# The opening of a graph network kernel: one block, half-column adjacency units, and the second batch prepared inside the first gates

**Trace summary.** How to read it: one execution, slowest core, us unless ns; L and a number is a source line. 1 busy time by engine, 2 the same in 40 slices (tenths; PEclk the granted TensorE clock), 3 DMA queues, 4 the chain that set the end, 5 groups by cost and what they waited for, 6 DMA issues and landing times. The chain is left out here.

```text
span 866.1 us, 12669 instructions
## 1 busy us (share of the span) xinstructions
PE 801.3 (93%) x3711; PEld 653.2 (75%) x3711; DVE 662.4 (76%) x1392; ACT 460.1 (53%) x722; POOL 291.3 (34%) x293
## 2 busy tenths in 40 slices
PE   4899999999999999999999999999999978887883
PEld 2688888887788888887888888888888867665662
DVE  5788767778976776888776778866666666899897
ACT  2444444486344445863444468544444327988872
POOL 5226000006870000089500001840000033788886
PEclk9899999999999999999999999999999967999997
DMA  9922223122612223134213221221001028464433
GB/s 304 331 93 86 68 90 108 68 92 68 206 67 91 98 78 115 61 97 157 91 67 109 91 96 55 91 68 37 18 18 36 0 74 230 141 180 142 121 91 92
DMA packets 73375, 89.29 MB, mean 103 GB/s; under 512 B 4404, under 2 KB 57094, under 8 KB 73350
## 3 DMA queue, kind: packets, MB, share of 16 engines
q1 hardware_dynamic: 68870, 76.51, 27.2%
q0 software_dynamic: 2880, 10.49, 4.0%
q10 hardware_dynamic: 1600, 2.00, 0.6%
HBM read 74.44 MB, written 14.55 MB: 103 GB/s over the span
## 5 line engine op out<-in xcount | busy, mean ns | idle before, releaser
L454 PE MATMUL ps_agg<-a_mat,nat_hi 128*128 128x512 f32 x640 | 251.2, 392 | 0.0
L454 PE MATMUL ps_agg<-a_mat,nat_lo 128*128 128x512 f32 x640 | 249.6, 390 | 0.0
L454 PEld LDWEIGHTS ps_agg<-a_mat,nat_hi 128*128 128x128 f32 x640 | 120.6, 188 | 24.9
L454 PEld LDWEIGHTS ps_agg<-a_mat,nat_lo 128*128 128x128 f32 x640 | 120.5, 188 | 24.8
L718 DVE SCALAR_TENSOR_TENSOR cand<-ps_hn,bias_hh,cand 128x512 f32<-128x512 f32 x80 | 60.0, 750 | 74.3 <-ACT cand L604 73.8
L635 ACT ACTIVATE hT_hi<-hT 128x512 fp32r<-128x512 f32 x64 | 40.5, 632 | 139.7 <-DVE hT L760 139.7
L391 POOL DMA_DIRECT2D x_dram<-xbuf x6 | 5.7, 943 | 317.9 <-DVE xbuf L684 317.9
L620 ACT ACTIVATE cand<-cand,bias_ih 128x512 f32<-128x512 f32 x80 | 58.0, 725 | 97.0 <-DVE cand L721 97.0
L604 ACT ACTIVATE cand<-ps_r,bias_rz 128x512 f32<-128x512 f32 x80 | 55.0, 688 | 81.8 <-PE ps_r L472 80.8
L768 DVE TENSOR_TENSOR hT_lo<-hT,hT_hi 128x512 fp32r<-128x512 f32 x64 | 48.1, 752 | 43.8 <-ACT hT_hi L635 43.8
L472 PE MATMUL ps_in<-agg_hi,w_cur 128*128 128x512 f32 x160 | 70.1, 438 | 0.0
(11 more groups left out here) (204 smaller groups left out, 1758.1 us busy)
## 6 DMA issues: line engine op xcount, KB each, us to landing
a_raw<-in_adj_dram SPq DMA_DIRECT2D x52, 512.0 KB, 3.3
w_cur<-wc_dram SPq DMA_DIRECT2D x38, 384.0 KB, 3.6
a_next<-in_adj_dram SPq DMA_DIRECT2D x12, 512.0 KB, 7.1
xn<-in_x_dram SPq DMA_DIRECT2D x8, 512.0 KB, 3.9
xbuf<-in_x_dram POOLq DMA_DIRECT2D x8, 512.0 KB, 4.3
z_in<-z_dram SPq DMA_DIRECT2D x8, 512.0 KB, 4.3
w_raw<-in_L_ffn_W_dram SPq DMA_DIRECT2D x32, 128.0 KB, 2.2
z_res<-z_dram SPq DMA_DIRECT2D x8, 512.0 KB, 4.6
```

The costliest lines, as they stand in the source:

```text
L454: mm = nc.tensor.matmul(ps_agg[h][:], part[lane][:, k, :], a_mat[lane][:, k, half(h)], start=(k == 0 and part is nat_hi), stop=(k == KB - ...
```

**Old kernel.**

| what | value |
|---|---|
| median of 3 runs | 868.23 us (867.84 to 869.65) |
| span of the profiled execution | 866.1 us |
| mean granted TensorE clock | 0.972 |
| TensorE matmul busy | 801.3 us, 93% |
| VectorE busy | 662.4 us, 76% |
| ScalarE busy | 460.1 us, 53% |
| GpSimd busy | 291.3 us, 34% |
| DMA moved | 89.29 MB, 103 GB/s on average |

**Computes.**

```python
x: (8, 1024, 128)   adj: (8, 1024, 1024), zeros and ones, all float32
h = layernorm(x)
A = (adj != 0)
for l in range(5):
    m = einsum('bnd,de->bne', h, weight[l])
    agg = einsum('bij,bid->bjd', A, m)
    gi, gh = agg @ w_ih.T + b_ih, h @ w_hh.T + b_hh      # r, z, n parts
    r, z = sigmoid(i_r + h_r), sigmoid(i_z + h_z)
    n = tanh(i_n + r * h_n)
    h = (1 - z) * n + z * h
x = x + h * mask
# then: layernorm, routing of each batch to 2 of 8 experts, gelu products, layernorm, residuals
```

**Patch.** The two blocks become one, with the PSUM of the second. The adjacency of both batches is cut into 16 units of 256 rows by 512 columns, ordered lane, column half, row group; ten buffers hold them, among them buffers that are not in use yet (`xbuf`, `z_nat`, `hT[1]`). Batch 0 is loaded and normalised in two halves. Batch 1 is loaded behind the fourth adjacency unit, its statistics are taken by VectorE, and ScalarE normalises it in the place of GpSimd. TensorE turns weights between aggregations and waits for each unit alone. The five weight products are spread over the opening; the last four are split by GpSimd and stored by the SP queue after the adjacency. The order on each engine up to the first loop is written out by hand. The loops behind it stay as they are.

```diff
-            rstd_first = sb("rstd_first", [P, KB])
-
-            a_first = [exact(a_next[:, 4 * r:4 * r + 4, :]).rearrange("p c n -> p (c n)") for r in range(4)] + [a_raw[:, r] for r in range(2)]
-            first_loaded = [sem(f"first_loaded{r}") for r in range(6)]
...
+            x_half_rstd = sb("x_half_rstd", [P, KB])
+            x1_rstd, x1_shift = sb("x1_rstd", [P, KB]), sb("x1_shift", [P, KB])
...
+            first_a = ([a_raw[:, r] for r in range(2)] + [exact(a_next[:, 4 * r:4 * r + 4, :]).rearrange("p c n -> p (c n)") for r in range(4)]
+                       + [xbuf[n][:].rearrange("p k d -> p (k d)") for n in range(2)] + [z_nat[:].rearrange("p k d -> p (k d)"), hT[1][:]])
+            FIRST = len(first_a)
+            FIRST_UNITS = 2 * KB
+
+            def first_tile(u):
+
+                return first_a[u if u < FIRST else 2 + (u - FIRST)]
+
+            def first_parts(u):
+
+                return u // KB, u // (KB // 2) % 2, u % (KB // 2)
...
-            def compare_first(c):
-
-                nc.vector.tensor_scalar(a_mat[c // KB][:, c % KB, :], a_first[c % 6], 0.0, None, ALU.not_equal).then_inc(a_compared, 1)
-
-
-            with ExitStack() as stage0:
-                sb0, ps0, sem = alloc_in(stage0, nc.sbuf_tensor), alloc_in(stage0, nc.psum_tensor), sem_in(stage0)
...
+            def compare_unit(vec, u, done_sem):
+
+                vec.wait_ge(first_loaded[u], 16)
+                lane, h, j = first_parts(u)
+                dst = a_mat[lane][:, 2 * j:2 * j + 2, h * HW:(h + 1) * HW]
+                src = first_tile(u).rearrange("p (k n) -> p k n", n=HW)
+                if u in POOL_UNITS:
+                    ins = vec.tensor_scalar(dst, src, 0.0, 0.0, ALU.is_equal, ALU.is_equal)
+                else:
+                    ins = vec.tensor_scalar(dst, src, 0.0, None, ALU.not_equal)
+                ins.then_inc(done_sem, 1)
...
+                ps_wc = [ps_agg[1], ps_agg[1], ps_agg[0], ps_agg[1], ps_hn]
...
-                    for c in range(CHUNKS - 2, CHUNKS):
-                        sp.wait_ge(a_compared, c - 5)
-                        sp.dma_start(a_first[c % 6], adj_rows[c * P:(c + 1) * P, :]).then_inc(first_loaded[c % 6], 16)
+                    for h in range(2):
+                        sp.dma_start(xn[0][:, hblocks(h), :], batch(x, 0)[:, hblocks(h), :]).then_inc(x_half_loaded[h], 16)
+                    for u in range(FIRST_UNITS):
+                        lane, h, j = first_parts(u)
+                        if u >= FIRST:
+                            wait_unit(sp, 2 + (u - FIRST))
+                        if u == HK:
+                            sp.dma_start(xn[1][:], batch(x, 1)).then_inc(x_second_loaded, 16)
+                        sp.dma_start(first_tile(u).rearrange("p (k n) -> p k n", n=HW),
+                                     adj[lane, 2 * j * P:(2 * j + 2) * P, half(h)].rearrange("(k p) n -> p k n", p=P)).then_inc(first_loaded[u], 16)
                     for dst, src in ((Wr_sb[:], Wr), (br_row[:], br.rearrange("(o e) -> o e", o=1)), (b1_sb[:], b1), (b2_sb[:], b2),
...
+                    sp.wait_ge(wc0_split, 1)
+                    sp.dma_start(wc_dram[0], exact(w_cur[0][:])).then_inc(wc_stored, 16)
+                    for n in range(1, LAYERS):
+                        sp.wait_ge(wc_split, n)
+                        sp.dma_start(wc_dram[n], wc_stage[n][:, :]).then_inc(wc_stored, 16)
...
+                    inverse_deviation(pool, mv1[0][:, 0:HK, :], x_half_rstd[:, 0:HK], first_stats, 1, first_rstd, 1, first_rstd)
+                    inverse_deviation(pool, mv1[0][:, HK:KB, :], x_half_rstd[:, HK:KB], stats_done, 1, norm_step, 1, norm_step)
+                    pool.wait_ge(wc0_split, 1)
+                    nc.gpsimd.tensor_copy(w_cur[1][:], exact(w_cur[0][:])).then_inc(w_cur_loaded[1], 16)
+                    inverse_deviation(pool, mv1[1], x1_rstd, stats_done, 2, norm_step, 3, norm_step)
+                    pool.wait_ge(norm_step, 4)
+                    nc.gpsimd.tensor_tensor(x1_shift[:], mv1[1][:, :, 0], x1_rstd[:], ALU.mult).then_inc(x1_scaled, 1)
+                    pool.wait_ge(x1_scaled, 1)
+                    nc.gpsimd.tensor_scalar(x1_shift[:], x1_shift[:], -1.0, None, ALU.mult).then_inc(x1_scaled, 1)
+                    for u in POOL_UNITS:
+                        compare_unit(pool, u, pool_compared)
+                    for n in range(1, LAYERS):
+                        pool.wait_ge(wc_raw, n)
+                        nc.gpsimd.tensor_copy(wc_stage[n][:, 0:G].bitcast(F32R), wc_stage[n][:, G:2 * G]).then_inc(wc_hi_done, 1)
+                        pool.wait_ge(wc_hi_done, n)
+                        nc.gpsimd.tensor_tensor(wc_stage[n][:, G:2 * G], wc_stage[n][:, G:2 * G], wc_stage[n][:, 0:G],
+                                                ALU.subtract).then_inc(wc_split, 1)
+                    pool.wait_ge(a_compared, FIRST_UNITS)
...
+                    def combine(n):
+                        nc.tensor.matmul(ps_wc[n][:, 0:G], w_T[:, n, :], w_ihT[:], start=True, stop=True).then_inc(wc_mm, 1)
+
+                    def aggregate_units(lane, h, nat_count, units):
+
+                        for j in units:
+                            if j == 0:
+                                pe.wait_ge(nat_ready, nat_count)
+                            if j == HK // 2:
+                                pe.wait_ge(nat_ready, nat_count + 1)
+                            wait_unit(pe, (2 * lane + h) * HK + j)
+                            for k in (2 * j, 2 * j + 1):
+                                for part in (nat_hi, nat_lo):
+                                    mm = nc.tensor.matmul(ps_agg[h][:], part[lane][:, k, :], a_mat[lane][:, k, half(h)],
+                                                          start=(k == 0 and part is nat_hi), stop=(k == KB - 1 and part is nat_lo))
+                            if j == HK - 1:
+                                mm.then_inc(agg_done, 1)
+
+                    pe.wait_ge(ident_ready, 1)
+                    pe.wait_ge(w_ih_loaded, 16)
+                    for g in range(3):
+                        tr = nc.tensor.transpose(ps_in[:, g * D:(g + 1) * D], w_ih_nat[:, g, :], ident[:])
+                    tr.then_inc(turned_on_pe, 1)
+                    pe.wait_ge(w_nat_loaded, 16)
+                    for n in range(LAYERS - 1):
+                        tr = nc.tensor.transpose(ps_r[:, n * D:(n + 1) * D], w_nat[:, n, :], ident[:])
+                    nc.tensor.transpose(ps_hn[:, 0:D], w_nat[:, LAYERS - 1, :], ident[:]).then_inc(turned_on_pe, 1)
+                    pe.wait_ge(x_normed, 1)
+                    x_to_features(0, 0)
+                    aggregate_units(0, 0, 1, range(0, 1))
+                    pe.wait_ge(w_turned, 3)
+                    combine(0)
+                    aggregate_units(0, 0, 1, range(1, HK // 2))
+                    pe.wait_ge(x_normed, 2)
+                    x_to_features(0, 1)
+                    pe.wait_ge(w_hh_loaded, 16)
+                    for g in range(3):
+                        tr = nc.tensor.transpose(ps_z[:, g * D:(g + 1) * D], w_hh_nat[:, g, :], ident[:])
+                    tr.then_inc(turned_on_pe, 1)
+                    pe.wait_ge(mask_loaded, 16)
+                    nc.tensor.transpose(ps_hn[:, 0:B * KB], mask_nat[:], ident[0:B * KB, 0:B * KB]).then_inc(mask_turned, 1)
+                    aggregate_units(0, 0, 1, range(HK // 2, HK))
+                    pe.wait_ge(mask_copied, 1)
+                    pe.wait_ge(hh_split, 1)
+
+                    def combine_first():
+                        pe.wait_ge(wc0_split, 1)
+                        combine(1)
+
+                    def combine_second():
+                        pe.wait_ge(agg_split, 1)
+                        combine(2)
+
+                    gates(0, 0, 0, True, lambda: None, combine_first)
+                    pe.wait_ge(wc_raw, 1)
+                    aggregate_units(0, 1, 1, range(HK))
+                    gates(1, 0, 1, False, lambda: None, combine_second)
+                    combine(3)
+                    pe.wait_ge(ln1_done[1], 1)
+                    pe.wait_ge(hT_ready[0], 2)
+                    pe.wait_ge(hT_hi_done[0], 4)
                     for h in range(2):
-                        x_to_features(0, h)
-                    pe.wait_ge(a_compared, KB)
-                    aggregate(0, 0, 1)
-                    aggregate(0, 1, None)
-                    slot(0, 0, 0, "head")
-                    slot(0, 0, 1, "head")
+                        x_to_features(1, h)
+                    pe.wait_ge(wc_raw, 2)
+                    aggregate_units(1, 0, 3, range(HK))
+                    pe.wait_ge(cand_done, 2)
+                    combine(4)
+                    pe.wait_ge(wc_raw, 3)
+                    aggregate_units(1, 1, 3, range(HK // 2))
+                    pe.wait_ge(hT_ready[1], 1)
+                    state_to_tokens(1, 1)
```

(181 more changed lines are left out.)

181 lines of the change are left out of this document (66 added, 115 removed).

**Outcome.** Change in run time: -0.57%.

| what | before | after |
|---|---|---|
| median of 4 runs each | 868.85 us (867.84 to 869.65) | 863.55 us (862.77 to 864.08) |
| span of the profiled execution | 866.1 us | 862.3 us |
| mean granted TensorE clock | 0.972 | 0.980 |
| TensorE matmul busy | 801.3 us | 798.5 us |

The ratio is 0.9943 with a 95% interval of 0.9931 to 0.9955, that is 5.0 us less (3.9 to 6.0). The forecast was 12 us less. The profiled executions differ by 3.8 us.

A forecast was written before the change was run, and what follows sets the result against it. The prediction took TensorE as saturated from the first aggregation to the last pair, so the opening only delays it. The opening's end moves from 52 to 40 us, about 12 us less: 868.2 to 856.0 us, range 852.5 to 860.5.

The forecast's parts named there:

- TensorE turns the first tokens at 8.5 us and aggregates at 10 us: Start of the opening: with half of x loaded first, first transposes at about 8.5 us, first aggregation at about 10 us.
- from there TensorE has 26 us of work, because the change leaves the work alone: Opening, from the first aggregation: TensorE's work stays 26 us, with transfers and VectorE among three others as long.
- VectorE's last comparison at 36 us, the awaited split at 40 to 41 us: Opening on VectorE: last comparison at 36 us, last aggregation's end at 37 to 38, next gates' split near 40 to 41.
- the split comes last in VectorE's order and gives back 2 to 3 us: End of the opening: TensorE wants the split at 38 us, VectorE has it near 40 to 41, losing 2 to 3.
- 37 to 38, 2 to 3 and 1 us: Opening's terms: last aggregation's end, loss to the late split, and possible semaphore delays in the hand-written order.
- behind the opening the shift arrives whole: Loops after the opening: unchanged, so the whole shift of about 12 us reaches the end, 868.2 to about 856 us.
- the clock as the way to slower: Opening: granted clock kept at 0.50 makes 26 us of work 52, time 878 us; chance of slower 0.03.

**Why the kernel is faster, and why by much less than 12 us.**

**Main cause of the gain.** The saturated run of TensorE starts sooner, at 13.96 us in place of 25.41 us, and takes longer, 34.14 us in place of 26.63 us. So it finished the opening's last aggregation at 48.10 us, against 52.04 us, and not at 37 to 38 us as forecast. Between 0.7 and 2.5 us of those 3.9 were left when the loop ran: a load released by TensorE came at 82.38, 80.62 and 81.38 us in three executions with the new opening, and at 83.09, 83.18, 82.54 and 83.55 us in four with the old one. The means differ by 1.6 us. With the weights loaded ahead of the adjacency the load came at 79.26 us, and with the next pair's tokens early as well at 78.27 us, with a ratio to the old kernel of 0.9910 (0.9887 to 0.9933). So the opening does carry through to the end, and what it is worth hangs on those two orders.

**The rest of the measured 5 us may not belong to the change.** In the profiled pair, 2.9 of 3.8 us lie at two changes of pair hundreds of microseconds later. VectorE is held up there beside GpSimd's adds: with the adds cut to a few columns in the old kernel, TensorE's waits of 1.99 and 1.98 us fell to none and 0.16 us. These waits come in two sizes, 1.99 and 1.37 us. The executions with the long ones took 321.9 to 322.1 us from the 99 us mark to the 421 us mark, those with the short ones 319.1 to 319.2 us. Either opening was seen with both: the new one had the long waits when only an unused tile of 8 columns was added, and the old one the short waits when GpSimd did one tiny fill more. The change had the short side in its profile and the old kernel the long one.

The same opening, with nothing but the fill or the tile added, was timed twice more. With the fill in both kernels, both profiles had the short waits and the medians were 866.36 and 863.69 us, 2.7 us apart. With the tile in both, on another chip, both had the long waits and the medians were 868.41 and 866.17 us, 2.2 us apart. Against the plain old kernel the ratios were 0.9977 (0.9966 to 0.9987) and 0.9969 (0.9956 to 0.9983), both outside the 0.9931 to 0.9955 of the measured 5 us. So where the profiles of both kernels have the same waits the opening is worth 2 to 3 us in timed runs. The other 2 to 3 us are about what the two sizes of wait differ by, but the waits of a timed run were not recorded, so that they come from there is not shown.

**Step: TensorE turns the first tokens at 8.5 us and aggregates at 10 us.** It failed. They were turned at 13.96 us, and the first aggregation started at 14.68 us. The forecast followed x alone, and overlooked that TensorE's order puts the transposes of `w_nat` before the tokens. These weights were issued at 2.19 us on ScalarE's queue, sooner than before (2.60 us), but no longer ahead of the adjacency: the SP queue issued the first unit at 2.00 us and four by 4.05 us, where the old kernel had issued the first at 3.70 us, behind the weights. `w_nat` took 10.6 us from issue to landing and cost TensorE 4.35 us of idle time. Issued ahead of the adjacency the wait was 0.61 us, the aggregation started at 11.40 us, and the opening ended 3.1 us sooner; held back until both queues started together, the opening gained as well. The last 1.4 us to the forecast 10 us are the first adjacency unit, whose comparison stands before the tokens' split in VectorE's order. In the Trainium skill, "DMA: Bandwidth & Descriptors", section "Issuing engines are not separate DMA queues", transfers issued by different engines share the same 16 DMA engines and interleave. The traces agree: 323 GB/s moved between 10 and 15 us, 1.14 of the DMA share, while `w_nat` was landing.

**Step: from there TensorE has 26 us of work, because the change leaves the work alone.** It failed, and the forecast gave the difference no term. The five weight products and the transposes of `w_hh`, done before the first aggregation in the old kernel, now stand between aggregations. TensorE was busy for 31.81 us in the stretch that had taken 26.63 us, with 136 matmuls in place of 120, and idle for 2.3 us. With weights and tokens early it was still busy for 31.0 of 33.3 us. No run took the products out, so what they cost at the end is not measured.

**Step: VectorE's last comparison at 36 us, the awaited split at 40 to 41 us.** The split is the subtraction that makes the lo part of the last aggregate, which the next gates need. Both came 9 to 10 us later: the last comparisons ended near 45.9 us and the split at 50.1 us. Half of that is the late start, since the first aggregation was 4.7 us later than forecast. The other half remained when the weights and tokens were early: the first aggregation then started at 11.95 us, 2 us late, and the split ended at 47.25 us, still 6 to 7 us late. There VectorE waited 2.60 us for the rounded weight product, which ScalarE takes only after work that TensorE has further down its order. And operations beside GpSimd were longer than the same ones in the old kernel: a comparison pair took 1.60 us and a subtraction 1.50 us, while GpSimd split the last weight product, where the old kernel had 1.28 and 0.69 us. With three comparisons of 0.98, 0.99 and 1.51 us in place of 0.68 that makes 2.6 us in all. A limit read as a sum of durations held no room for any of this.

**Step: the split comes last in VectorE's order and gives back 2 to 3 us.** Right in kind, and about half in size. TensorE stood 1.38 us for it at 50.32 us, and 1.05 and 0.47 us for the two splits before it. By its own terms (37 to 38, 2 to 3 and 1 us) the forecast came to about 41 us and not to the 40 that it subtracted from 52.

**Step: behind the opening the shift arrives whole.** It failed in both directions. Part of the lead was lost at 61 and 70 us (waits of 0.97 and 0.25 us), because the tokens of batch 2 were issued behind the store of the last weight product, at 49.72 us in place of 33.54 us, and the statistics on them stand before the state update in VectorE's order. Loaded earlier, both waits vanished. And the loop itself is not of fixed length, as told above.

**Step: the clock as the way to slower.** It did not come to that. The forecast's worst case was 26 us of work at half clock. The granted clock was 1.00 in every stretch of the opening, also from 10 to 15 us, where TensorE was busy for 2.16 us of 5. Yet after 4.35 us of idle time its matmuls of 512 columns started 0.42 us apart, the pace of the lower level (1.2 GHz), and 0.24 us apart only from 18.41 us. Read from these starts against the same sequence later in the opening, that is an estimated 1.6 us. The old opening has such a slow stretch too, from 27.57 to 28.43 us, also after an idle time (4.48 us). So the granted clock did not show the pace here. The clock of the old kernel fell in its opening (0.50 from 20 to 25 us), and to 0.66 of full speed on average from 407 to 412 us, after a wait of 1.98 us. With the tiny fill the old opening had 1.00 throughout and reached its last aggregation's end at 52.10 us in place of 52.04 us, so the first of these falls shows no cost at that mark.

**What to carry to other kernels.**

When a stage is merged into the one behind it, its work moves with it: add what it costs the saturated engine there, even if the total is unchanged. Its inputs compete with the bulk load: issue what the first instruction of the saturated engine needs ahead of the bulk, on the same queue, and look for in-order neighbours that wait for something else. Load the next stage's data before stores that hang on late work, since one late load in front of a state update takes a lead back far from the change. And mark a place behind the changed stage that the saturated engine releases, and compare it in several executions of both kernels: here one pair of profiles put 0.7 us at the change and 2.9 us at waits that both kernels can have.

**What the runs showed of the hardware.**

The interplay of GpSimd and VectorE at the changes of pair had two outcomes and nothing between: all ten profiled kernels with the adds whole had either a split of 2.59 to 2.61 us and waits of 1.98 to 1.99 us, or one of 1.78 to 1.90 us and waits of 1.37 to 1.40 us. Each of the three with the long waits also had the clock fall at one of the two places, and none with the short ones had.

The rows show what the size follows. GpSimd's 128x512 add, before and then after:

```profile
229.55 1.31 POOL L397 TENSOR_TENSOR z_fold<-z_nat 128x512 f32<-128x512 f32 x1
```

```profile
228.20 1.31 POOL L339 TENSOR_TENSOR z_fold<-z_nat 128x512 f32<-128x512 f32 x1
```

The split ends 0.55 to 0.56 us after the end of the add in either case (231.42 and 230.86 us, 230.06 and 229.51 us). The long split had started 0.74 us before the add, during GpSimd's issue of the store, and the short one within 0.01 us of it. In the Trainium skill, "GPSIMD Engine Reference", section "Key points", GpSimd shares its SBUF interfaces with VectorE and contends with its operations of two SBUF inputs. The traces agree in that the split, which reads two tiles of SBUF, grew from 0.69 to 2.6 us beside GpSimd's add of 1.31 us, and did not when the add was cut, although the split began at the same point of the store's issue.

A lower mean granted clock did not go with longer timed runs. On the three chips of the experiments 26 of 51 executions of the old kernel had a mean clock of 0.977 or lower; their mean spans were 864.5, 864.1 and 866.3 us, against 864.3, 864.3 and 866.6 us for the others on the same chip. With the new opening 1 of 39 executions had it so low.

The new opening was slower to the 83 us mark in one execution than in another by 1.8 us (82.38 and 80.62 us) with the opening untouched; the old one varied by 1.0 us (82.54 to 83.55 us). These are single executions, not all on one chip.
